# Second attention of a graph layer: a ninth half place in the memory of x, the order of the first MLP's sums and statistics, and a third bank for them

## The diff under test

The four buffers of two halves become nine half places; the ninth lies in the memory of `x_sb`. The rows of x are stored to DRAM (`x_dram`, 2 MB) after the first layer, and loaded back into `x_back`, the memory of place 5, at the end of the second attention. Five halves are loaded before the second attention instead of four. TensorE's and SyncE's loops over the tiles are written out. In the first MLP the sums of chunk 0 are completed before the first half of chunk 3's; chunk 6 gets a bank of its own (7); the statistics of feature half 0 are computed ahead of chunk 4's elu, and its affine a chunk earlier. In the first use of att, the last `spread_rinv` of tile 14 moves ahead of the first multiplication of tile 15.

```diff
-        ring = [[at(f"ring{b}{c}", [P, 2, N], kib) for c, kib in enumerate(where)]
-                for b, where in enumerate(((96, 112), (32, 48), (64, 80), (128, 144)))]
+        places = [at(f"place{n}", [P, 2, N], kib) for n, kib in enumerate((96, 32, 64, 112, 48, 80, 128, 144, -0.25))]
+        x_back = at("x_back", [P, T, D], 80)
...
-            return n if n < NCH else 4 + n % 2
+            return n if n < NCH else (4, 5, 7, 4)[n - NCH]
...
+        HALVES = [(n, 0) for n in range(3)] + [(n, 1) for n in range(3)] + [(n, c) for n in range(3, T) for c in range(KC)]
+        PLACES = 9
+        KEPT = (0, 1, 3, 4)
...
+            sp.wait_ge(x1_ready, T)
+            sp.dma_start(x_dram[:], x_sb[:]).then_inc(x_out, 16)
             spill(0, 0, first=True)
...
+            def load_half(k):
+                n, c = HALVES[k]
+                first = H * f_tile(n) + 2 * c
+                sp.dma_start(places[k % PLACES][:], att_dram[first:first + 2].rearrange("h p n -> p h n")
+                             ).then_inc(place_in[k % PLACES], 16)
             for h in range(H):
                 sp.wait_ge(att_out[h], 16 * (T - 2))
+            sp.wait_ge(x_out, 16)
+            sp.wait_ge(hn_ready, T)
+            load_half(8)
             sp.wait_ge(hmax_ready, H * T)
-            load_ring(3, 1, 0)
+            load_half(6)
             sp.wait_ge(eT_filled, 2 * (H * T - 2))
-            load_ring(2, 0, 0)
+            load_half(2)
             sp.wait_ge(eT_filled, 2 * H * T)
-            load_ring(2, 0, 1)
+            load_half(5)
             sp.wait_ge(hb_ready, KC * NCH)
-            load_ring(3, 1, 1)
...
-            for b, c in ((0, 0), (1, 0), (0, 1), (2, 0), (1, 1), (2, 1), (3, 0), (3, 1)):
-                sp.wait_ge(y_done, y_count(b, c))
-                load_ring(b, b + 2, c)
-            with sp.Fori(2, T // 4) as r:
-                refill(r)
+            load_half(7)
+            for k in range(PLACES, KC * T):
+                sp.wait_ge(y_done, k - PLACES + 1)
+                load_half(k)
+            sp.wait_ge(y_done, half_no(T - 5, 1) + 1)
+            sp.dma_start(x_back[:], x_dram[:]).then_inc(x_back_in, 16)
...
             transpose_e(T - 1, T - 1, 3)
-            attend_pair(T - 1, 1, 0, 1)
             pe.wait_ge(xc_ready, T - 1)
             spread_rinv(T - 1, 0)
+            attend_pair(T - 1, 1, 0, 1)
...
-                    if n >= NCH + 2:
-                        pe.wait_ge(z_relu, n - 1)
+                    if n == NCH + 3:
+                        pe.wait_ge(z_relu, NCH + 1)
...
-            for n in range(NCH):
+            for n in range(3):
                 mlp_enc(n, 0)
-            for n in range(KC * NCH):
-                if n >= NCH:
-                    mlp_enc(n, 0)
+            mlp_enc(0, 1)
+            mlp_enc(3, 0)
+            for n in range(1, NCH):
+                mlp_enc(n, 1)
+            for n in range(NCH, KC * NCH):
+                mlp_enc(n, 0)
                 mlp_enc(n, 1)
...
+            def attend_emb(n, c):
+                k = half_no(n, c)
                 place, at0 = y_place(n, c)
+                if k == 0:
+                    pe.wait_ge(z_relu, NCH + 3)
+                if k in KEPT:
+                    src = att_of(f_tile(n))[:, 2 * c:2 * c + 2]
+                else:
+                    src = places[k % PLACES]
+                    pe.wait_ge(place_in[k % PLACES], 16 * place_loads(k))
...
-            step(3, 3, 1)
-            with pe.Fori(1, T // 4) as r:
-                for b in range(4):
-                    step(4 * r + b, b, r + (1 if b > 1 else 0))
+            for n in range(3, T):
+                attend_emb(n, 0)
+                mlp(n - 1)
+                attend_emb(n, 1)
             mlp(T - 1)
...
             def hidden(n):
+                if n == NCH:
+                    stats_hb(n - 1)
+                    moments_hb(0)
                 dve.wait_ge(z_exp, n + 1)
...
-                if n == NCH + 1:
+                if n == NCH:
                     affine_hb(0)
-                if n > 0:
+                elif n > 0:
                     stats_hb(n - 1)
-                if n == NCH:
-                    moments_hb(0)
...
+            dve.wait_ge(x_back_in, 16)
...
-                                  x_sb[:, 2 * n:2 * n + 2], ALU.add).then_inc(o_ready, 1)
+                                  x_back[:, 2 * n:2 * n + 2], ALU.add).then_inc(o_ready, 1)
```

More of the change, by code:

```diff
@@ L56, in build @@
     att_dram = nc.dram_tensor("att_dram", [T * H, P, N], F32)
+    x_dram = nc.dram_tensor("x_dram", [P, T, D], F32)
     with ExitStack() as ctx:
@@ L287, in build @@
         emb_ready = sem("emb_ready")
-        ring_in = [[sem(f"ring_in{b}{c}") for c in range(KC)] for b in range(4)]
+        place_in = [sem(f"place_in{n}") for n in range(9)]
+        x_out = sem("x_out")
+        x_back_in = sem("x_back_in")
         y_done = sem("y_done")
@@ L365, in f_tile, with half_no, place_loads @@
             return T - 2 + n if n < 2 else n - 2
+        HALVES = [(n, 0) for n in range(3)] + [(n, 1) for n in range(3)] + [(n, c) for n in range(3, T) for c in range(KC)]
+        PLACES = 9
+        KEPT = (0, 1, 3, 4)
+        def half_no(n, c):
+            return HALVES.index((n, c))
+        def place_loads(k):
+            return k // PLACES + (0 if k % PLACES in KEPT else 1)
         def y_count(n, c):
-            return (3 * c + n + 1) if n < 3 else KC * n + c + 1
+            return half_no(n, c) + 1 if isinstance(n, int) else KC * n + c + 1
         XN1_DVE = NCH - 1
@@ L440, in _ @@
             store_att(H * (T - 2) - 1, H - 1)
-            def load_ring(b, tile, c):
-                sp.dma_start(ring[b][c][:], att_dram[bass.ds(H * tile_no(tile) + 2 * c, 2)].rearrange("h p n -> p h n")
-                             ).then_inc(ring_in[b][c], 16)
+            def load_half(k):
[3 more added lines that the diff above has]
+                             ).then_inc(place_in[k % PLACES], 16)
             for h in range(H):
                 sp.wait_ge(att_out[h], 16 * (T - 2))
+            sp.wait_ge(x_out, 16)
+            sp.wait_ge(hn_ready, T)
+            load_half(8)
             sp.wait_ge(hmax_ready, H * T)
-            load_ring(3, 1, 0)
+            load_half(6)
             sp.wait_ge(eT_filled, 2 * (H * T - 2))
-            load_ring(2, 0, 0)
+            load_half(2)
             sp.wait_ge(eT_filled, 2 * H * T)
-            load_ring(2, 0, 1)
+            load_half(5)
             sp.wait_ge(hb_ready, KC * NCH)
-            load_ring(3, 1, 1)
-            def refill(r):
-                for b in range(4):
[L459 to L463, removed]
-            for b, c in ((0, 0), (1, 0), (0, 1), (2, 0), (1, 1), (2, 1), (3, 0), (3, 1)):
-                sp.wait_ge(y_done, y_count(b, c))
-                load_ring(b, b + 2, c)
-            with sp.Fori(2, T // 4) as r:
-                refill(r)
+            load_half(7)
[4 more added lines that the diff above has]
+            sp.dma_start(x_back[:], x_dram[:]).then_inc(x_back_in, 16)
             for n in range(T // 2):
@@ L1177, in y_place @@
                 return bank[5 if isinstance(n, int) and n == 1 else 6], 0
-            def attend_emb(n, src, c):
+            def attend_emb(n, c):
+                k = half_no(n, c)
                 place, at0 = y_place(n, c)
-                if not isinstance(n, int) or n > 2:
+                if k == 0:
[5 more added lines that the diff above has]
+                    pe.wait_ge(place_in[k % PLACES], 16 * place_loads(k))
+                if n > 2:
                     pe.wait_ge(yt_ready, KC * (n - 1) + c + 1)
@@ L1185, in attend_emb @@
                 for j in range(T):
-                    if isinstance(n, int) and n == 0 and j % TPC == 0:
+                    if n == 0 and j % TPC == 0:
                         pe.wait_ge(emb_ready, NCH * c + j // TPC + 1)
@@ L1204, in mlp @@
                 last.then_inc(zd_done, 1)
-            def step(n, b, loads):
-                pe.wait_ge(ring_in[b][0], 16 * loads)
-                attend_emb(n, ring[b][0], 0)
-                mlp(n - 1)
[L1211 to L1225, removed]
-            step(3, 3, 1)
-            with pe.Fori(1, T // 4) as r:
-                for b in range(4):
-                    step(4 * r + b, b, r + (1 if b > 1 else 0))
+            project_emb(0)
+            for n in range(3):
+                attend_emb(n, 0)
+            project_emb(1)
+            attend_emb(0, 1)
+            attend_emb(1, 1)
+            mlp(0)
+            attend_emb(2, 1)
+            mlp(1)
+            for n in range(3, T):
+                attend_emb(n, 0)
+                mlp(n - 1)
+                attend_emb(n, 1)
             mlp(T - 1)
```

## What the kernel has to compute

```python
Xn = _batchnorm(Xc, enc_bn_gamma, enc_bn_beta)            # Xc: first use of att
emb = _mlp_block(Xn, enc_mlp_W, enc_mlp_b, ...)           # the first MLP
# _mlp_block(x, Wm, bm, g, b): _batchnorm(elu(x @ Wm.T + bm) + x, g, b)
Yh = emb.reshape(n, H, D).transpose(1, 0, 2)
Y = jnp.einsum('hij,hjd->hid', att, Yh)                   # second use of att
Y = jnp.einsum('hnd,hed->hne', Y, W)
Yc = jax.nn.elu(Y.transpose(1, 0, 2).reshape(n, F))
out = _mlp_block(Yc, dec_mlp_W, dec_mlp_b, ...)
...
x = x + out                                               # x: the rows after the first layer
```

## The kernel as it stood

| what | value |
|---|---|
| median of 3 runs | 735.09 us (733.56 to 737.44) |
| the profiled execution: its own time, its span | 734.09 us, 732.3 us |
| granted TensorE clock, mean | 0.995 |
| busy TensorE, VectorE, ScalarE, GpSimd | 682.6, 565.0, 440.6, 175.1 us |
| DMA, whole span | 174.37 MB, mean 238 GB/s |
| loads of att halves (ring from att_dram) | 28 of 2048 KB, 19.9 us from issue to landing (median) |
| start of the first MLP's sums, of the second attention, end of its last MLP sum | 559.37, 579.00, about 717.4 us |

### Profiler output for the unedited kernel

One profiled execution on the slowest core, in us unless ns is written; L12 is line 12 of the kernel. 1 busy time (PEld: TensorE's weight loads), 2 busy tenths in 40 slices (PEclk: granted clock), 3 DMA queues, 4 the chain that ended last, 5 costly groups with the idle time before them and its releaser, 6 DMA issues.

```text
span 732.3 us, 18066 instructions
## 1 busy us (share of the span) xinstructions
PE 682.6 (93%) x7224; PEld 604.5 (83%) x7224; DVE 565.0 (77%) x949; ACT 440.6 (60%) x570; POOL 175.1 (24%) x184
## 2 busy tenths in 40 slices
PE   8999999999999967999999999999999999999985
PEld 7878888888888866887888788888886799999884
DVE  4868887888888778999999999999986934333325
ACT  4733434434334489999999999999994302112112
POOL 1600010010000046444444454445420000000000
PEclk9999999999999998999999999999999999999999
DMA  6106353453443323787777777777617099999973
GB/s 209 81 0 230 136 196 128 151 193 115 164 179 115 144 115 137 294 319 297 312 298 310 309 310 299 312 307 300 232 43 304 18 417 425 424 427 429 427 306 116
DMA packets 29545, 174.37 MB, mean 238 GB/s; under 512 B 3504, under 2 KB 9008, under 8 KB 9008
## 3 DMA queue, kind: packets, MB, share of 16 engines
q1 hardware_dynamic: 29488, 173.56, 60.6%
HBM read 95.96 MB, written 77.59 MB: 237 GB/s over the span
## 4 chain that ended last, share of the span: by engine, by line
PE 43%; issue 24%; DVE 16%; ACT 15%; POOL 1%; DMA 1%; DVEq 0%; POOLq 0%; ACTq 0%
PE banks L973 12%; PE banks L946 11%; PE banks L1068 7%; ACT eb L717 6%; DVE att L1485 5%; PE banks L955 4%; DVE eb L1474 3%; ACT eb_more L717 3%; PE banks L1081 2%; ACT att L725 2%; ACT eb L712 2%; DVE eb_more L1474 2%; PE banks L1140 1%; PE banks L932 1%; PE banks L987 1%
## 5 line engine op out<-in xcount | busy, mean ns | idle before, releaser
L1081 PE MATMUL banks<-att,xw 128*64 128x128 f32 x1920 | 118.1, 276 | 0.0
L1068 PE MATMUL banks<-ident,eb 128*128 128x128 f32 x704 | 93.7, 284 | 20.4 <-ACT eb L717 17.1
L1081 PEld LDWEIGHTS banks<-att,xw 128*64 128x64 f32 x1920 | 103.6, 137 | 10.1 <-issue 9.4
L1068 PEld LDWEIGHTS banks<-ident,eb 128*128 128x128 f32 x704 | 78.7, 144 | 34.9 <-ACT eb L717 21.7
L1485 DVE COPY att<-banks 128x1536 f32<-128x1536 f32 x60 | 104.8, 1747 | 1.6 <-PE banks L1068 1.6
L1190 PE MATMUL banks<-ring,emb 128*64 128x128 f32 x1792 | 101.3, 273 | 4.0 <-DMA ring<-att_dram 4.0
L1474 DVE CUSTOM_DVE_ANT_0 eb<-eb,adjt 128x2048 f32<-128x2048 f32 x43 | 104.4, 2430 | 0.3 <-POOL eb L541 0.3
L1190 PEld LDWEIGHTS banks<-ring,emb 128*64 128x64 f32 x1792 | 98.2, 137 | 5.5 <-DVE scratch L1672 3.9
L973 PE MATMUL banks<-vhl,att_hl 128*128 128x512 f32 (+1 forms) x512 | 101.9, 346 | 0.6 <-ACT att_hl L644 0.6
L644 ACT ACTIVATE att_hl<-banks 128x512 fp32r<-128x512 f32 x64 | 38.3, 601 | 97.1 <-PE banks L955 95.8
L946 PE MATMUL banks<-khl,qcur 128*128 128x512 f32 x384 | 95.1, 397 | 1.6 <-DVE qhl L1280 1.6
(11 more groups left out here) (166 smaller groups left out, 976.5 us busy)
## 6 DMA issues: line engine op xcount, KB each, us to landing
att_dram<-att SPq DMA_DIRECT2D x56, 1024.0 KB, 5.1
ring<-att_dram SPq DMA_DIRECT2D x28, 2048.0 KB, 19.9
adjt<-in_adj SPq DMA_DIRECT2D x16, 1024.0 KB, 6.7
adjm_dram<-msk SPq DMA_DIRECT2D x16, 1024.0 KB, 4.8
adjt<-adjm_dram SPq DMA_DIRECT2D x16, 1024.0 KB, 7.1
x_sb<-in_x SPq DMA_DIRECT2D x4, 512.0 KB, 7.4
out<-ob SPq DMA_DIRECT2D x8, 256.0 KB, 2.4
wqkv<-in_wqT SPq DMA_DIRECT2D x1, 256.0 KB, 4.1
```

The lines of the kernel that those rows point to most:

```text
L1068: last = pe.transpose(bank[n][:, t * P:(t + 1) * P], slot(m, h)[:, j * P:(j + 1) * P], ident[:])
L1081: last = pe.matmul(bank[4 + KC * b + c][m * E:(m + 1) * E, 0:P], xw[:, j, h * E:(h + 1) * E], att_of(i)[:, h, j * P:(j + 1) * P], start=(j ...
```

## On the chip

New time over old: 0.992, so faster.

| | before | changed |
|---|---|---|
| median of 5 runs, first comparison | 735.6 us (733.56 to 737.44) | 729.08 us (728.79 to 729.62) |
| ratio, 95% interval | | 0.992 [0.9903, 0.9938] |
| median, second comparison | 734.47 us (8 runs) | 729.76 us (5 runs), ratio 0.9951 [0.9928, 0.9975] |
| profiled span | 732.3 us | 727.3 us |

The kernel is about 5 us faster. The two profiled spans differ by 5.0 us. The 6.5 us of the first comparison rest on only five times of before; 19 further ones, taken with the experiments, have a median of 734.75 us.

The account below looks back on a forecast made before the run. TensorE and the full DMA engines (428 GB/s) were taken to run neck and neck in the second attention. From 735.1 us, 3.7 us of load waits and 1.3 us in the first MLP came off: 730.1 us, range 727.3 to 733.3.

Parts of the forecast that it names:

- one load fewer in the full stretch: Second attention: the ninth place takes one load from the saturated stretch, so the last half lands about 4.9 us sooner.
- The mis-sized term of the loads: Second attention: removing TensorE's waits for loads, 4.0 us in all, was taken to gain 3.7 us.
- TensorE needs a little less for a half: Second attention: TensorE's time per half, with its MLP share, was put slightly under the load's 4.9 us.
- The mis-sized term of the MLP: First MLP: the new order was taken to gain 1.3 us, part being lost again to VectorE.
- chunk 0's earlier sum: First MLP: completing chunk 0 one sum earlier brings ScalarE's first Exp forward by about 0.9 us.
- 0.7 us for the statistics: First MLP: moving the statistics ahead of chunk 4's elu saves one VectorE pass, about 0.7 us.
- The term left out: Second attention: written-out loops got no term in the sum; their instruction fetch appeared only as a risk of 10 us.
- a slower kernel of 740 us: Second attention: instruction fetch stalls TensorE 0.4 us at each of 26 later halves, 10 us; chance of slower 0.06.
- The return of x: End of second attention: 4.9 us of DMA, but issued behind the last half and wanted some 12 us later.
- The store of x: After the first layer: it falls where TensorE waits for nothing that it delays, so no cost was counted.

Follow-up runs that it names:

- second comparison: The changed kernel run once more, unaltered, beside the kernel before, on the chip of the x-first variant: 729.76 against 734.47 us, ratio 0.9951.

## Afterwards

### Why the prediction's total was right, and which of its terms were not

The prediction gave 730.1 us, 5.0 us less than before, and the kernel took 729.08 and 729.76 us in two comparisons. The total is right. Two of the prediction's terms were mis-sized and one was missing, and that they cancel is luck.

Sizes below are distances inside one trace, from a small VectorE operation ahead of the first MLP, which the change doesn't move, to the start of the second attention's last half: 149.60 us before and 144.54 us after.

**The main cause: one load fewer in the full stretch.** The prediction said that the ninth half place takes one load of 2048 KB, 4.9 us at the rate of the loads, out of the stretch in which the DMA engines are full. That is what happened: with the ninth place and the round trip of x taken away, all else kept, the kernel took 734.81 us against 734.75 us of the kernel before, none of the gain, and its last half came 4.95 us later in the stage. With the MLP's part undone and the ninth place kept it took 730.21 us.

**The mis-sized term of the loads.** The prediction took 3.7 us for this, since TensorE had waited for loads only 4.0 us and would then set the pace itself. That step failed. TensorE still waits for the last two halves, 0.8 us in all, so the last half still starts when it lands, and the end moves by the whole transfer: 4.95 us, or 4.86 us with the old MLP. The sum of the waits understated it because a wait costs more than the idle time recorded for it. Behind waits TensorE takes 9.85 us for a tile, 1.54 us of them idle, so 8.31 us without them; unhindered it takes 7.86 us. That makes 0.22 us more for each of the two waits. Without the ninth place there are seven waits of 4.6 us in all, with it two of 0.8 us: 3.8 us less idle time and five times 0.22 us are 4.9 us. "TensorE needs a little less for a half" was also too mild: it needs 7.86 us for a tile where the loads need 9.85. It lives on a store of landed halves that runs out just at the end.

**The mis-sized term of the MLP.** The prediction took 1.3 us for the new order of sums and statistics: 0.9 us for chunk 0's earlier sum and 0.7 us for the statistics, less something. The second attention does start earlier, by 0.9 us (16.79 us behind the small VectorE operation instead of 17.71), but from other parts. By the same measure the first MLP's sums begin 0.39 us earlier, which the prediction did not count; the likely reason is the `spread_rinv` that moved ahead of a multiplication. The first Exp comes 0.68 us earlier, so chunk 0's earlier sum gives about 0.3 us and not 0.9: after the sums of feature half 0 TensorE stands idle for 0.30 us until VectorE has normalised the rows of feature half 1. The affine comes 0.92 us earlier, so the statistics give about 0.2 us and not 0.7. No run separates these parts, or the third bank. And as loads set the end, what counts is when the load starts that waits for the end of the first MLP: it is issued 0.68 us earlier (21.44 us behind the VectorE operation instead of 22.12), and the last half moved by 0.65 us with eight places and 0.74 us with nine. Whole times do not resolve it: with eight places the variant with the new order was 0.3 us slower in its median than the one without.

**The term left out.** Writing out the loops was taken as free unless instruction fetch stalled TensorE, which would have led to a slower kernel of 740 us. It did not stall it. But with the loops written out and the loads in the order of need, all else as before, the last half came 0.54 us later in the stage, at 734.49 us in all. There 0.28 instead of 0.13 MB of instructions pass through the full DMA engines, 0.35 us at 425 GB/s or about 0.5 us by their share of the engines' time; that this is the cause is argued and not shown.

The sum in the stage: 4.95 + 0.65 - 0.54 = 5.06 us, which is 149.60 - 144.54 by construction, as each step is measured from the last; the spans, an independent number, differ by 5.0 us.

**The return of x.** The prediction said that it costs nothing, as it is issued behind the last half. Right: x landed at 712.3 us, 7.0 us ahead of the first addition that needs it (719.30 us). The order is what makes it right: with x issued just ahead of the last half, the kernel took 738.83 us, 9.1 us more, and the last half came 6.4 us later, 4.9 us for the transfer and 1.5 us because one of the last half's 16 landing signals came late. The store of x, too, shows no cost: the VectorE operation ahead of the first MLP stands at 561.40 us with it and at 561.86 us in the variant without. The Trainium skill ("DMA: Bandwidth & Descriptors", Queues, rings and completion order) says that on each DMA engine descriptors are consumed in ring order, but that completion is not first in, first out for the engine that issues. The later landing by 6.4 us agrees with the first; no run here tests the second. What the prediction did not see is how near the edge this lies: a wait of 6.69 us also took TensorE's clock from 1.00 to 0.50, 2.4 to 1.2 GHz (0.51 from 710.8 to 717.6 us), and the last half took 2.3 us more. The Trainium skill ("TensorE: Matmul & The Clock Gate", What's actually happening) says that the throttled state is the default and activity releases it. This trace agrees, 0.50 behind the wait and 1.00 again from 721 to 726 us.

**Places or early loads.** It is mostly the number of halves that land before the full stretch. With eight places, the early one in the memory of x kept and the one whose load waits for the end of the MLP taken out, the kernel took 730.38 us, and 3.75 of the 4.95 us stayed. The other 1.2 us stays open. While TensorE freed no place for some microseconds, the loads fell to 371 GB/s in the stretch from 598 to 604 us, where the changed kernel moved 425, which is 0.8 us of loads; but this stream had begun 0.9 us sooner, and one of the last half's 16 landing signals came 1.8 us behind the other fifteen.

### What to carry to other kernels

Where a saturated stream of loads feeds a faster engine that lives on a stock, count the transfers from the first moment at which the stream is full to the last landing: each one moved out of that stretch is worth its whole transfer time, for as long as the engine still waits for the last landing, even if the waits seen sum to less. Memory that is idle in the stretch can be lent for that, if its contents go back behind the last urgent load in the same queue and not ahead of it. An engine's earlier start counts there only as far as it starts the stream earlier.

### What the runs showed of the hardware

- Issued ahead of the last half, the transfer of x, 2048 KB like a half of att, delayed it by 6.4 us, where a half costs 4.9 us. That is not a property of x, though its pieces are of 16 KB and those of a half of 8 KB. x itself landed at 706.3 us there (issued at 677.53 us, 28.8 us to landing), 4.8 us behind the start of the half before it (701.55 us); the half behind it was late. In the changed kernel x stands last, and x is late: it lands at 712.3 us (issued at 678.49 us, 33.8 us to landing), 6.4 us behind the start of the last half (705.94 us). In both traces fifteen of the last transfer's 16 landing signals come 4.9 us behind those of the transfer before it, and the sixteenth 1.5 us behind them. A piece of 16 KB takes 611 ns in these traces, one of 8 KB 309 ns, so per byte they cost the same. A packet of instructions, 0.88 us long, runs in this time in both (from 706.1 and 706.6 us); whether it is what holds the sixteenth back is not shown.
- The DMA engines don't run dry together. In the changed kernel half of their time is idle for 3 us ahead of the last landing:

```profile
707.00:710.00 3.00, 2.65 (x50) 2.41 (x46) 1.10 (x4) 0.00 (x0) 0.00 (x0) 1.00 0.51 213
```

- One wait of 6.69 us on TensorE cost 2.3 us more behind it, since the clock was at 0.50 from 710.8 to 717.6 us. A shorter pause can do it too: in the changed kernel, behind waits of 0.51, 0.28 and 1.81 us, 32 transposes took 5.38 us at a clock of 0.61 (713 to 717 us), and in its second trace, behind 0.57, 0.27 and 1.81 us, 3.71 us at 1.00. It cost nothing there, as TensorE would have waited for ScalarE otherwise (2.2 us in the second trace, 0.6 us in the first); the spans are 727.3 and 727.2 us.
- The first 16 us are about 3 us longer in two of the traces, because matmuls run at half the pace: eight transposes of the weights take 1.95 us from 8.86 us on in the trace with the loops written out, and 1.07 us from 7.62 us on in that of before. The views print a granted clock of 1.00 for both, but nothing is on record there: the first record of the clock, at 1.00, begins at 14.9 and 15.0 us in these two traces and at 5.1 to 7.5 us in the six others. So these two executions stayed at the lower level for longer after their start, as far as the pace of the matmuls shows it.
